# Smaller units of h with x loaded later, a_lo products one piece behind up to piece 40, and 22 warm-up products

**Profiler page.** The page is one execution under the profiler, slowest core; times in us unless marked ns, Lnnn a source line. Parts: engine busy times, 40 slices in busy tenths (PEclk is TensorE's granted clock), DMA queues, the critical chain, the costliest instruction groups (busy, mean ns, idle before and its releaser), DMA issues.

```text
span 709.3 us, 7976 instructions
## 1 busy us (share of the span) xinstructions
PE 704.1 (99%) x3082; PEld 578.3 (82%) x3082; DVE 627.6 (88%) x488; ACT 526.3 (74%) x400; POOL 40.5 (6%) x23
## 2 busy tenths in 40 slices
PE   8999999999999999999999999999999999999998
PEld 4888888888888888888888888888888888888886
DVE  4999998989999999999898888888988898889885
ACT  4999877878777878778767677776767676767673
POOL 2001111011010111010000000000000000000000
PEclk9999999999999999999999999999999999999999
DMA  9999999999999999999999999999999999999990
GB/s 360 420 420 420 420 420 418 419 421 418 420 418 419 421 419 418 420 420 412 414 407 412 381 406 377 395 399 390 417 420 422 424 418 423 421 419 423 412 413 18
DMA packets 44389, 285.73 MB, mean 403 GB/s; under 512 B 4928, under 2 KB 5440, under 8 KB 11840
## 3 DMA queue, kind: packets, MB, share of 16 engines
q1 hardware_dynamic: 43776, 283.72, 97.5%
q10 hardware_dynamic: 576, 1.51, 0.6%
HBM read 281.02 MB, written 4.19 MB: 402 GB/s over the span
## 4 chain that ended last, share of the span: by engine, by line
PE 99%; DMA 1%; DVE 0%; SPq 0%; DVEq 0%; issue 0%
PE acc L450 16%; PE acc L455 16%; PE acc L451 16%; PE acc L439 16%; PE acc L428 16%; PE acc L434 16%; PE acc L414 1%; DMA raw<-early_dram 1%; DVE finished L357 0%; SPq L200 0%; DVEq L121 0%; DVEq L356 0%
## 5 line engine op out<-in xcount | busy, mean ns | idle before, releaser
L338 DVE TENSOR_TENSOR a_lo<-raw,a_hi 128x2048 fp32r<-128x2048 f32 (+1 forms) x276 | 581.9, 2120 | 55.5 <-ACT a_hi L294 55.1
L294 ACT ACTIVATE a_hi<-raw 128x2048 fp32r<-128x2048 f32 (+1 forms) x320 | 493.2, 1562 | 167.4 <-PE acc L455 100.1
L450 PE MATMUL acc<-a_hi,h_hi 128*128 128x512 f32 x512 | 199.2, 389 | 0.0
L451 PE MATMUL acc<-a_hi,h_lo 128*128 128x512 f32 x512 | 199.2, 389 | 0.0
L428 PE MATMUL acc<-a_hi,h_hi 128*128 128x512 f32 x504 | 162.7, 390 | 0.0
L434 PE MATMUL acc<-a_hi,h_lo 128*128 128x512 f32 x504 | 162.3, 389 | 0.0
L455 PE MATMUL acc<-a_lo,h_hi 128*128 128x512 f32 x512 | 136.8, 389 | 0.0
L439 PE MATMUL acc<-a_lo,h_hi 128*128 128x512 f32 x504 | 134.9, 389 | 0.0
L450 PEld LDWEIGHTS acc<-a_hi,h_hi 128*128 128x128 f32 x512 | 96.1, 188 | 20.0
L455 PEld LDWEIGHTS acc<-a_lo,h_hi 128*128 128x128 f32 x512 | 96.1, 188 | 20.0
L451 PEld LDWEIGHTS acc<-a_hi,h_lo 128*128 128x128 f32 x512 | 96.1, 188 | 19.9
(11 more groups left out here) (15 smaller groups left out, 30.9 us busy)
## 6 DMA issues: line engine op xcount, KB each, us to landing
raw<-tall_dram SPq DMA_DIRECT2D x128, 1024.0 KB, 7.9
raw<-wide_dram SPq DMA_DIRECT2D x126, 1024.0 KB, 10.2
res_sb<-res_dram SPq DMA_DIRECT2D x16, 512.0 KB, 9.6
out_dram<-finished SPq DMA_DIRECT2D x15, 256.0 KB, 8.7
x_sb<-x_dram SPq DMA_DIRECT2D x14, 256.0 KB, 10.4
raw<-early_dram ACTq DMA_DIRECT2D x2, 512.0 KB, 7.3
raw<-early_dram SPq DMA_DIRECT2D x2, 512.0 KB, 6.2
x_sb<-x_dram ACTq DMA_DIRECT2D x1, 256.0 KB, 11.2
```

Source lines behind the costliest of these rows:

```text
L294: nc.scalar.activation(a_hi[:, q % SPLIT_SLOTS, cols], raw[:, q % RAW_SLOTS, cols], ACT.Copy).then_inc(hi_ready, 1)
L338: nc.vector.tensor_tensor(a_lo[:, q % SPLIT_SLOTS, cols], raw[:, q % RAW_SLOTS, cols], a_hi[:, q % SPLIT_SLOTS, cols].bitcast(fp32), ALU.s ...
L450: nc.tensor.matmul(bank, h_hi[:, k, :], a_hi[:, slot, cols], start=(k == 0), stop=False)
L451: nc.tensor.matmul(bank, h_lo[:, k, :], a_hi[:, slot, cols], start=False, stop=False)
```

**Old kernel.**

- time, median of 3 (lowest to highest): 710.77 us (710.41 to 710.91)
- profiled execution: its time, its span: 711.08 us, 709.3 us
- PE busy, matmuls: 704.1 us (99%), 3082
- DVE busy: 627.6 us (88%)
- ACT busy: 526.3 us (74%)
- DMA rate at steady pace in the wide part: 419 to 421 GB/s
- chain that ended last: PE, DMA: 99%, 1%

**Task.**

```python
def reference(x, adj, L0_gnn_h):              # x: (8192, 128), adj: (8192, 8192), L0_gnn_h: (8192, 128), all fp32
    h = jnp.maximum(_layernorm(x, axis=-1), 0.0)
    return x + (1.0 - 0.1) * (adj @ h) + 0.1 * L0_gnn_h
```

**Change tried.** The units of h after the first four blocks have two blocks instead of four. x of blocks 4 to 7 is no longer loaded by ScalarE's queue beside the first pieces and is no longer summed ahead of piece 2; each unit's x is loaded five or six pieces ahead of its use, and statistics, scaling and the split into h_hi and h_lo follow at fixed pieces. Up to piece 40 the products of h_hi with a_lo of a piece are issued behind the a_hi products of the next piece. ScalarE makes a_hi in four steps up to piece 39 (before: 23), VectorE makes a_lo of each piece in one instruction (before: two up to piece 23). The products of zeros at the start are 22 instead of 18. The rings of x and h keep their 24 and 16 blocks.

```diff
-EARLY, EARLY_LOW = 2, 24
+EARLY, EARLY_LOW = 2, 0
...
-FINE = range(NATIVE, EARLY_LOW)
+LAG = 40
+FINE = range(NATIVE, LAG)
...
-UNIT = 4
-UNITS = BLOCKS // UNIT
-X_RING, H_RING = 6, 4
-GROUPS = [(0, 1), (1, UNIT)] + [(_b, _b + UNIT) for _b in range(UNIT, BLOCKS, UNIT)]
-LOAD_X_AT = {7: 2}
-STATS_AT, AGGREGATE_AT, SHIFT_AT = {7: [8, 9], 8: [10, 11]}, {8: 3}, {NATIVE: 2, 10: 3}
-SCALE_AT, HIGH_H_AT, LOW_H_AT = {3: (1, 0), 4: (1, 1), 12: (2, 0), 13: (2, 1)}, {5: 1, 14: 2}, {6: 1, 15: 2}
-for _u in range(3, UNITS):
-    _d = UNIT * QUADS * _u - 11
-    LOAD_X_AT[_d] = _u
-    for _k in range(UNIT):
-        STATS_AT[_d + _k] = [_u * UNIT + _k]
-    AGGREGATE_AT[_d + 4] = SHIFT_AT[_d + 5] = _u + 1
-    SCALE_AT[_d + 7], SCALE_AT[_d + 8] = (_u, 0), (_u, 1)
-    HIGH_H_AT[_d + 9] = LOW_H_AT[_d + 10] = _u
+FIRST, UNIT = 4, 2
+UNITS = [(0, FIRST)] + [(_b, _b + UNIT) for _b in range(FIRST, BLOCKS, UNIT)]
+GROUPS = [(0, 1), (1, FIRST)] + UNITS[1:]
+X_RING, H_RING = 24, 16
+LATE = 16
+LOAD_X_AT = {}
+STATS_AT, AGGREGATE_AT, SHIFT_AT = {}, {}, {}
+SCALE_AT, HIGH_H_AT = {}, {}
+for _u in range(1, len(UNITS)):
+    _a = UNITS[_u][0]
+    _due = QUADS * _a
+    if _a < LATE:
+        LOAD_X_AT[_due - 5] = _u
+        STATS_AT[_due - 5] = [_a, _a + 1]
+        AGGREGATE_AT[_due - 5] = SHIFT_AT[_due - 4] = _u + 1
+        SCALE_AT[_due - 2] = _u
+    else:
+        LOAD_X_AT[_due - 6] = _u
+        STATS_AT[_due - 6] = STATS_AT.get(_due - 6, []) + [_a]
+        STATS_AT[_due - 5] = [_a + 1]
+        AGGREGATE_AT[_due - 5] = SHIFT_AT[_due - 4] = _u + 1
+        SCALE_AT[_due - 2] = _u
+    HIGH_H_AT[_due - 1] = _u
...
-WARM_UP = 18
+WARM_UP = 22
...
-            act.dma_start(x_sb[:, UNIT:2 * UNIT, :], x[:, UNIT:2 * UNIT, :]).then_inc(x_landed[2], 16)
...
-            for k in range(UNIT, 2 * UNIT):
-                wait_x(k)
-                last = statistics(k)
-            last.then_inc(stats_ready, 1)
-            aggregate(2)
             for q in range(NATIVE, PIECES):
                 low_a(q)
                 for k in STATS_AT.get(q, []):
...
                 if q in SHIFT_AT:
                     make_shift(SHIFT_AT[q])
-                if q in LOW_H_AT:
-                    low_h(LOW_H_AT[q])
+                if q in HIGH_H_AT:
+                    low_h(HIGH_H_AT[q])
...
-            for q in range(NATIVE, WIDE_PIECES):
+
+            def high_products(q):
+
                 k, quad, slot = q // QUADS, q % QUADS, q % SPLIT_SLOTS
-                fresh = quad == 0 and (k == NATIVE_BLOCKS or k % UNIT == 0)
+                fresh = quad == 0 and (k == NATIVE_BLOCKS or k == UNITS[unit_of(k)][0])
                 if fresh:
-                    pe.wait_ge(h_hi_ready, k // UNIT + 1)
-
+                    pe.wait_ge(h_hi_ready, unit_of(k) + 1)
...
-                    if fresh and half.start == 0:
-                        pe.wait_ge(h_lo_ready, k // UNIT + 1)
-                    for j in half:
+                    if fresh and step.start == 0:
+                        pe.wait_ge(h_lo_ready, unit_of(k) + 1)
+                    for j in step:
...
+            def low_products(q):
+                k, quad, slot = q // QUADS, q % QUADS, q % SPLIT_SLOTS
                 for j in range(QUAD):
...
+            for q in range(NATIVE, WIDE_PIECES):
+                high_products(q)
+                if NATIVE < q <= LAG:
+                    low_products(q - 1)
+                if q >= LAG:
+                    low_products(q)
```

More of the change, by code:

```diff
@@ L106, in part_of, with unit_of @@
     return seg * PARTS.get(q, 1) // QUAD
+def unit_of(k):
+    return 0 if k < FIRST else 1 + (k - FIRST) // UNIT
 def pieces_of_chunk(c):
@@ L132, in build @@
         a_lo = sb("a_lo", [P, SPLIT_SLOTS, PIECE], fp32r)
-        x_sb = sb("x_sb", [P, X_RING * UNIT, F])
-        h_full = sb("h_full", [P, H_RING * UNIT, F])
+        x_sb = sb("x_sb", [P, X_RING, F])
+        h_full = sb("h_full", [P, H_RING, F])
         res_sb = sb("res_sb", [P, 2, SEG])
@@ L140, in build @@
         var_eps = sb("var_eps", [P, BLOCKS])
-        exponent = sb("exponent", [P, UNIT])
+        exponent = sb("exponent", [P, FIRST])
         rstd = sb("rstd", [P, BLOCKS])
@@ L145, in build @@
         acc = ctx.enter_context(nc.psum_tensor("acc", [P, WIDE, SEG], fp32))
-        x_landed = [sem(f"x_landed{n}") for n in range(UNITS + 1)]
+        x_landed = [sem(f"x_landed{n}") for n in range(len(UNITS) + 1)]
         part_landed = [[sem(f"part_landed{s}_{i}") for i in range(2)] for s in range(RAW_SLOTS)]
@@ L187, in in_x @@
         def in_x(k):
-            return k % (X_RING * UNIT)
+            return k % X_RING
         def in_h(k):
-            return k % (H_RING * UNIT)
+            return k % H_RING
         block = ctx.enter_context(nc.Block())
@@ L197, in load_x @@
             def load_x(n, a, b):
-                if a >= X_RING * UNIT:
-                    sp.wait_ge(h_full_ready, a // UNIT - X_RING + 1)
+                if a >= X_RING:
+                    sp.wait_ge(h_full_ready, unit_of(b - 1 - X_RING) + 1)
                 sp.dma_start(x_sb[:, in_x(a):in_x(a) + b - a, :], x[:, a:b, :]).then_inc(x_landed[n], 16)
@@ L227, in _ @@
                     u = LOAD_X_AT[q]
-                    load_x(u + 1, u * UNIT, (u + 1) * UNIT)
+                    load_x(u + 1, *UNITS[u])
                 load_piece(q)
@@ L263, in high_h, with scale_unit @@
                 act.wait_ge(h_full_ready, u + 1)
-                a, at = u * UNIT, in_h(u * UNIT)
-                nc.scalar.activation(h_hi[:, a:a + UNIT, :], h_full[:, at:at + UNIT, :],
+                a, b = UNITS[u]
+                nc.scalar.activation(h_hi[:, a:b, :], h_full[:, in_h(a):in_h(a) + b - a, :],
                                      ACT.Copy).then_inc(h_hi_ready, 1)
[L268 to L281, removed]
+            def scale_unit(u):
+                a, b = UNITS[u]
+                act.wait_ge(scale_ready, u + 1)
+                if a >= H_RING:
+                    act.wait_ge(h_lo_ready, unit_of(b - 1 - H_RING) + 1)
+                scale_h(range(a, b)).then_inc(h_full_ready, 1)
+            act.dma_start(x_sb[:, 1:FIRST, :], x[:, 1:FIRST, :]).then_inc(x_landed[1], 16)
             for q, i in BY_SCALAR:
                 load_part(act, q, i, dict(parts(q))[i])
-            act.dma_start(x_sb[:, UNIT:2 * UNIT, :], x[:, UNIT:2 * UNIT, :]).then_inc(x_landed[2], 16)
             act.wait_ge(scale_ready, 1)
-            scale_h(range(1, UNIT)).then_inc(h_full_ready, 1)
+            scale_h(range(1, FIRST)).then_inc(h_full_ready, 1)
             act.wait_ge(first_h_ready, 1)
@@ L296, in _ @@
                 if q in SCALE_AT:
-                    scale_unit(*SCALE_AT[q])
+                    scale_unit(SCALE_AT[q])
                 if q in HIGH_H_AT:
@@ L306, in wait_x @@
             def wait_x(k):
-                if k % UNIT == 0 and k:
-                    dve.wait_ge(x_landed[k // UNIT + 1], 16)
+                if k == UNITS[unit_of(k)][0]:
+                    dve.wait_ge(x_landed[unit_of(k) + 1], 16)
             def aggregate(g):
@@ L327, in low_h @@
             def low_h(u):
-                a, at = u * UNIT, in_h(u * UNIT)
+                a, b = UNITS[u]
                 dve.wait_ge(h_hi_ready, u + 1)
-                nc.vector.tensor_tensor(h_lo[:, a:a + UNIT, :], h_full[:, at:at + UNIT, :],
-                                        h_hi[:, a:a + UNIT, :].bitcast(fp32), ALU.subtract).then_inc(h_lo_ready, 1)
+                nc.vector.tensor_tensor(h_lo[:, a:b, :], h_full[:, in_h(a):in_h(a) + b - a, :],
+                                        h_hi[:, a:b, :].bitcast(fp32), ALU.subtract).then_inc(h_lo_ready, 1)
             def low_a(q):
@@ L371, in _ @@
             dve.wait_ge(x_landed[1], 16)
-            for k in range(1, UNIT):
+            for k in range(1, FIRST):
                 last = statistics(k)
@@ L416, in _ @@
                 last.then_inc(piece_used, 1)
-            for q in range(NATIVE, WIDE_PIECES):
+            def high_products(q):
                 k, quad, slot = q // QUADS, q % QUADS, q % SPLIT_SLOTS
-                fresh = quad == 0 and (k == NATIVE_BLOCKS or k % UNIT == 0)
+                fresh = quad == 0 and (k == NATIVE_BLOCKS or k == UNITS[unit_of(k)][0])
                 if fresh:
-                    pe.wait_ge(h_hi_ready, k // UNIT + 1)
+                    pe.wait_ge(h_hi_ready, unit_of(k) + 1)
                 bounds = [0] + (ends(q, PARTS) if q in FINE else [2, 4])
-                for half in [range(a, b) for a, b in zip(bounds, bounds[1:])]:
-                    for j in half:
+                for step in [range(a, b) for a, b in zip(bounds, bounds[1:])]:
+                    for j in step:
                         cols = slice(j * SEG, (j + 1) * SEG)
```

**Forecast.** The prediction took TensorE to bound the kernel. A head gain of 1.1 us against about 1.3 us given back by late h_lo summed to +0.2 us: 711.0 us predicted, range 708.9 to 713.3.

**Effect.** The edit cost 0.72% of the run time.

| | before | after |
|---|---|---|
| time, median of 6 (lowest to highest) | 710.80 us (710.41 to 711.05) | 715.80 us (715.70 to 715.97) |
| profiled execution: its time, its span | 711.08, 709.3 us | 715.83, 714.0 us |
| chain that ended last: PE, ACT, DVE, DMA | 99%, 0%, 0%, 1% | 86%, 5%, 4%, 3% |

The changed kernel is 5.0 us slower: ratio 1.0072, 95% interval 1.0061 to 1.0083.

A forecast was written before the change was run, and what follows sets the result against it.

The forecast's parts named there:

- What bounds the kernel: Whole run: TensorE, 99% of the chain, does not pause from piece 3 at 17.73 us; only the first 18 us can be gained.
- The wait for h_lo: VectorE, small units: h_lo comes last, behind a whole a_lo of 2.29 us and statistics and aggregation of about 0.9 us.
- Its size: TensorE up to piece 40: h_lo some 0.7 us late at piece 8, 0 to 0.4 us at later units, about 1.3 us.
- The gain of the head: Start, before the first a_hi product: four more warm-up products close the gap and piece 2 lands earlier, gaining 1.1 us.
- The earlier landing of piece 2: Loads at the start: 256 KB less x ahead of piece 2, which landed at 12.6 us, is 0.6 us at 420 GB/s.
- The distance of piece 3: Start: piece 3 is still 2.8 us behind when the first a_hi product starts near 12.6 us.
- The strongest way to slower: TensorE: 0.4 us lost at each of eight units, and fuller VectorE holding it, give 713 us; chance of slower 0.30.

**Why the prediction missed: the right wait at a fifth of its size, and a gain that was not shown to be the change's.**

The main cause of the 5.0 us is that TensorE waits for h_lo, the low part of h that VectorE makes, at each of the nine units of h from piece 8 to piece 40. It takes two parts of the change together: the lag (up to piece 40 the a_lo products of a piece are issued behind the a_hi products of the next) and the small units with their new places. With the lag alone in the kernel before the ratio was 1.0004 (0.9994 to 1.0013); with all of the change but the lag it was 1.0010 (1.0000 to 1.0019); with both it is 1.0072 (1.0061 to 1.0083). The lag lets TensorE reach a unit's first product one set of a_lo products sooner against the other engines, and the new places put h_lo last on VectorE, right ahead of its use, behind a whole a_lo of 2.29 us and 0.88 us of the next unit's statistics. With h_lo moved ahead of both in the changed kernel no such wait was left, and the time fell from 715.8 to 712.1 us, 3.7 of the 5.0 us.

Step by step:

- **What bounds the kernel.** The prediction said that TensorE, in the kernel before, does not pause behind the first 18 us, so that any pause up to piece 40 is a loss. That held: the pauses from piece 8 to piece 40 add to 6.3 us, less 1.6 us of a shorter head, and the spans differ by 4.7 us.
- **The wait for h_lo.** It said that h_lo of each small unit would come last on VectorE and named what stands ahead of it. That is what the trace shows, in that order.
- **Its size, the step that failed.** It put 0.7 us at piece 8 and 0 to 0.4 us at each later unit, about 1.3 us in all. Measured were 6.3 us: 1.5 us at piece 8, 0.45 to 0.9 us at each of the seven units at pieces 12 to 36 (4.5 us), and 0.25 us at piece 40. The sum was low by its own terms too: eight later units at 0 to 0.4 us are 0 to 3.2 us, and it counted 0.6 us. At piece 8 the lateness of h_lo was 1.3 us, of which 0.88 us are statistics and aggregation and 0.42 us h_lo itself. At the later units the loss does not heal, and the rows show the engines that make h_lo themselves released by TensorE:

```profile
45.16 2.20 ACT L303 ACTIVATE a_hi<-raw 128x512 fp32r<-128x512 f32 x4 [1.41 <-PE acc L447]
56.70 2.20 ACT L303 ACTIVATE a_hi<-raw 128x512 fp32r<-128x512 f32 x4 [1.18 <-PE acc L447]
```

  In these rows of the changed kernel's timeline ScalarE has waited for a_lo products of TensorE (L447) before it splits pieces 14 and 18, the first steps of the chain that ends in h_lo of pieces 16 and 20: scaling, the next a_hi, a_lo, the statistics, h_lo. The products that waited for these h_lo start at 53.80 and 65.34 us, both 8.64 us behind those rows. So after a pause all start again from the same relation, and the next unit is late again: pieces 16, 20 and 24 lost 0.65 to 0.7 us each. That the release by TensorE keeps the loss alive is read from these rows and was not tested by itself. Such a lateness counts once for every unit, so an error of some 0.5 us at each of eight units became about 4 us.
- **The gain of the head.** It said that four more warm-up products (products of zeros) at 0.223 us close the gap ahead of the direct products (the fp32 products of pieces 0 and 1), that these then come every 0.43 us instead of at first every 0.86 us, and that with 256 KB less x ahead of piece 2 this saves 1.1 us. In the two profiled executions the first split product (of h_hi and a_hi of piece 2) moved by 1.6 us, from 14.41 to 12.82 us, and the pitch was 0.43 us throughout. But the gap did not close: the 22 warm-up products took 4.24 us, 0.22 us more than the 18 before, and 0.95 us of idle followed (before: 0.90 us). With 18 in the changed kernel the pitch was 0.43 us just the same and the first split product started at 12.93 us. With 22 in the kernel before it started at 12.95 us, and the ratio was 0.9998 (0.9988 to 1.0007). So the part of the 1.6 us that comes with the pitch is not shown to be the change's; between the profiles with the short pitch the change gives about 0.1 us, less than variants of the changed kernel with the same start differ (12.71 to 13.10 us). Whether 22 products make the long pitch rarer stays open, as the interval leaves room for 0.8 us. Against the profile of the kernel before with 22 products (span 708.3 us) the changed kernel's span is 5.7 us longer. The earlier landing of piece 2 (a_hi starts at 11.44 us, in the kernel before with 22 warm-up products at 11.93 us) gives little, because the direct products end later than that. The distance of piece 3 was misread: its a_hi started 2.6 us behind that of piece 2 in the trace before (15.22 and 12.61 us), not 2.8 us; the sum does not use it.
- **The strongest way to slower** was put at 713 us, with 0.4 us lost at eight units and VectorE fuller. Its late h_lo was the right mechanism; a VectorE too full by small units was not, as with all of the change but the lag the ratio was 1.0010. The measured 715.8 us lies outside the range of 708.9 to 713.3 us because of the same size.

What stays open: with h_lo first, 1.5 us over the kernel before remain (1.0020, 1.0011 to 1.0030). The trace shows waits for a_lo where the lag ends, with VectorE waiting about 0.6 us for GpSimd at most units, but no run separates these, and the kernel before has such waits for GpSimd (10.0 us in 11 places) without a late a_lo behind the first 18 us. No profile of the changed kernel had the long pitch at the start, so whether a shorter head is kept to its end is open too.

**What to carry to other kernels.**

When a change lets the bounding engine ask for an operand sooner, walk the producer's program order up to that operand and compare both times at one unit: a small result placed behind long work that nobody is waiting for is the one that will be late. If the producers are released by the consumer, as in the rows here, expect the same lateness at every unit, and multiply it instead of hoping that it heals. And read the first microseconds from more than one execution before a gain is taken from them.

**What the runs showed of the hardware.**

The pitch of the direct fp32 products at the start differs between profiled executions with the same 18 warm-up products ahead: 0.86 us until 9.56 us in the profile of the kernel before, and 0.43 us throughout in two other kernels (the changed one, and the kernel before with the lag), with idle gaps of 1.27 and 1.03 us ahead of the direct products that were longer than the 0.90 us of the former. The factor of two is that of TensorE's two levels, 1.2 and 2.4 GHz, but the granted clock reads 1.00, the upper level, between 6 and 9.5 us in the profile before, so that the clock makes the difference is not shown. The Trainium skill, "TensorE: Matmul & The Clock Gate", section "What's actually happening" of Part 1, says that one kernel shows different numbers of products at the lower level from run to run; these traces fit that, though they are of three kernels, each profiled once.

GpSimd's power of 128 x 2 values took 0.80 us when it started 0.16 us ahead of VectorE's a_lo and 2.67 us when it started 0.17 us behind the start of one; then it ended 0.55 us after the a_lo. The Trainium skill, "SBUF — State Buffer", section "SBUF: two separate sides", says that a VectorE operation with two SBUF inputs and a GpSimd operation that reads SBUF lock each other out, and that whichever starts first holds the ports. The longer power agrees with that. The other direction does not show: the a_lo that started 0.16 us behind the power took 2.28 us, no longer than others (2.29 us).
